# A two-layer graph network kernel: the one-hot tile and the projected sums move to PSUM

## The chip, the cores and the metric

The kernel runs on one core of one Trainium2 chip. The metric is the device time of one execution in microseconds (us). The core has five engines: TensorE (PE in the profile, PEld for its weight loads), VectorE (DVE), ScalarE (ACT), GpSimd (POOL) and SyncE (SP, which here only issues DMAs). All have their own instruction queue and run it in order; they meet at semaphores.

## The reference

There are 6250 nodes with 512 features and 106250 edges, sorted by destination node. Two layers are computed one after the other:

```python
def _L0_gnn_ref(x, weight, edge_weight, edge_src, edge_dst):
    support = jnp.matmul(x, weight)
    msgs = support[edge_src] * edge_weight[:, None]
    return jax.ops.segment_sum(msgs, edge_dst, num_segments=6250)

def _L1_gnn_ref(x, W, b, edge_weight, edge_src, edge_dst):
    support = x @ W
    msgs = support[edge_src] * edge_weight[:, None]
    agg = jax.ops.segment_sum(msgs, edge_dst, num_segments=6250)
    return jax.nn.relu(agg + b) + x

h = jnp.maximum(_layernorm(x, axis=-1), 0.0)
x = x + _L0_gnn_ref(h, L0_gnn_weight, edge_weight, src, dst)
h = jnp.maximum(_layernorm(x, axis=-1), 0.0)
x = x + _L1_gnn_ref(h, L1_gnn_W, L1_gnn_b, edge_weight, src, dst)
```

All tensors are float32. The kernel first sums the weighted rows of h over the edges and then multiplies the sums by the weight matrix, which is the same by linearity.

## The kernel before

**Stages.** First h is made for all nodes and stored to HBM as pairs of float16 (a high part and a remainder, 1024 values a row). Then each layer goes over the edges in 52 blocks of 16 chunks of 128 edges. A block has four groups (q = 0 to 3) of four chunks. After six blocks (LAG) the sums of the first tile of 128 nodes are complete, and from then on each block also finishes one tile, until all 49 tiles (TILES) are done. The first layer's end makes h for the second layer and stores it; the second layer can start only when that is in HBM.

**A group, engine by engine.**
- GpSimd gathers the 128 rows of each chunk from HBM by an indirect DMA (L451), four for each group, 1664 in all. It waits for the indices of the block (`s_idx`) and, ahead of each group, until TensorE has summed the group that used the same four row buffers before (`s_sum`; there are 16 row buffers, four groups).
- VectorE makes the one-hot matrix of the group in `make_hot`, three groups ahead: L934 compares `iota_w` with `relT` and writes `hot`, 128 x 168 bf16; L939 multiplies `hot` by the three parts of the edge weights in `w3` and writes `hot3`, 128 x 504 bf16.
- TensorE sums the group (`add_up`, L704: eight matmuls into bank q of PSUM). ScalarE copies the sum to SBUF (L602, `agg`). TensorE folds it with four float32 matmuls of two passes each (`fold_up`, L715) into bank 4 or 5, by turns; the fold of a group is queued behind the sum of the next one. VectorE adds the folded columns into `aggT` (`add_in`, L959), two groups later in its own order.

**A tile.** In a block that finishes a tile, ScalarE copies the tile of `aggT` to `stage` (L566), and TensorE projects it behind the fold of q = 1 (`project`, `product`, L686) into bank 6 or 7, by turns. VectorE takes the tile's finish in steps, one for each of q = 1, 2, 3, each behind that group's `make_hot` and `add_in`. In the first layer (`finish_first`), step 1 adds the residual and takes the moments (L889, L891, L894), step 2 makes the scale and shift (L897, L899), ScalarE applies them with Relu twice (L584, L585), and step 3 makes the remainder (L904) and the new x (L907). In the second layer (`finish_second`), step 1 adds the bias (L914) and step 2 makes the output (L920). SyncE loads and stores the tiles.

**Order.** The order on each engine is written out by hand: TensorE runs sum q, fold q - 1, and the projection behind q = 1; VectorE runs for each q L934, L939, L959 and then a step of the finish. The last two tiles of a layer are projected straight from `aggT` behind the layer's last add.

**A second form.** The functions also hold a general form for edge lists that don't fit the windows (`Else` branches); it isn't run with these inputs.

Of the kernel before, what the change touches and what calls it, by code (L numbers as in the profile page):

```python
# [23 lines left out]
def gnn_kernel(nc, x, src, dst, edge_weight, w_first, w_second, bias, out):  # L24
# [6 lines left out]
    N, D = x.shape  # L31
# [30 lines left out]
    with ctx:  # L62
# [55 lines left out]


        hot3 = part(4 * GC * P // 2).bitcast(bf16).rearrange("p (b c m) -> p b c m", b=4, c=GC)  # L120
        hot = part(2 * GC * WIN // 2).bitcast(bf16).rearrange("p (b c j) -> p b c j", b=2, c=GC)

        xt = part(3 * D).rearrange("p (b d) -> p b d", b=3)
        ht = part(3 * D).rearrange("p (b d) -> p b d", b=3)
        pair_words = part(3 * D)
# [23 lines left out]


        ps = ctx.enter_context(nc.psum_tensor("ps", [P, 8, D], f32))
        turned = [ps[:, 2 * k:2 * k + 2, :].rearrange("p a b -> p (a b)") for k in range(3)]


# [93 lines left out]
        def _(sp):  # L248
# [56 lines left out]

            def store_second(t, b):
                n0, n = whole(t)
                sp.wait_ge(s_out, t + 1)
                sp.dma_start(node_rows(out, t), out_t[0:n, b, :]).then_inc(s_ost[b], 16)

            for l in range(2):
# [178 lines left out]
        def _(act):  # L490
# [85 lines left out]
                act.activation(std[:, b, 0:1], mv[:, b, 0, 1:2], ACT.Sqrt, bias=eps[:, :],  # L576
                               scale=1.0 / SCALE ** 2).then_inc(s_std, 1)

            def relu_tile(n, b, stored):
                act.wait_ge(s_shift, n + 1)  # L580
                act.wait_ge(s_pair, START + n - 1)
                if stored is not None:
                    act.wait_ge(s_hst[b], stored)
                act.activation(ht[:, b, :], xt[:, b, :], ACT.Relu, bias=shift[:, b, 0:1], scale=rstd[:, b, 0:1])  # L584
                act.activation(pair[:, b, 0:D], xt[:, b, :], ACT.Relu, bias=shift[:, b, 0:1],  # L585
                               scale=rstd[:, b, 0:1]).then_inc(s_h, 1)

            act.sem_inc(s_evac, START)
            with act.If(flag == 1):
                for l in range(2):  # L590
                    def body(i, take=True, first=False, last=False):
                        for m in range(2):
                            bl = 2 * i + m
                            t = bl - LAG
                            n = l * TILES + t
                            if take and not (last and m):
                                stage_tile(n, m, t, START + l * GROUPS + GB * (bl - 1))
                            for q in range(GB):
                                g = l * GROUPS + bl * GB + q
                                act.wait_ge(s_sum, START + g + 1)  # L600
                                act.wait_ge(s_fold, START + g - 1)
                                act.activation(agg[:, q % 2, :], ps[:, q, :], ACT.Copy).then_inc(s_evac, 1)  # L602
                                if take and l == 0 and q == (0 if last and m else 1):
                                    std_tile(n, m)
                                    if not (last and m):
                                        clear(t)
                                if take and l == 0 and q == (1 if last and m else 2):
                                    relu_tile(n, m, None if first else 16 * (i - LAG // 2))
                                if last and (m, q) in ((0, 2), (1, 0)):

                                    stage_tile(n + 1, 1 - m, t + 1, START + l * GROUPS + GB * bl)

                    with act.Fori(0, LAG // 2) as i:
                        body(i, take=False)
                    body(LAG // 2, first=True)
                    with act.Fori(LAG // 2 + 1, BLOCKS // 2 - 1) as i:
                        body(i)
                    body(BLOCKS // 2 - 1, last=True)

                    n, t = l * TILES + TILES - 3, TILES - 3  # L620
                    if l == 0:
                        std_tile(n, 0)
                    act.sem_inc(s_stage, 2)
                    if l == 0:
                        relu_tile(n, 0, 16 * (PAIRS - 1))
                        std_tile(n + 1, 1)
                        relu_tile(n + 1, 1, 16 * (PAIRS - 1))
                        std_tile(n + 2, 2)
                        relu_tile(n + 2, 2, None)
                        clear(TILES - 4, 4)  # L630
            with act.Else():
                for l in range(2):
                    with act.Fori(0, CHUNKS) as c:
                        n = l * CHUNKS + c
                        act.wait_ge(g_sum, n + 1)
                        act.activation(agg[:, 1, :], ps[:, 0, :], ACT.Copy, scale=1.0 / SCALE).then_inc(g_msg, 1)

                    def gen_tile(t, b, stored, buf=None):
                        n = l * TILES + t
                        buf = b if buf is None else buf  # L640
                        act.dma_start(agg[:, 0, :], sum_dram[bass.ds(t * P, P), :]).then_inc(g_ld, 16)
                        act.wait_ge(g_tr, n + 1)
                        act.wait_ge(s_proj, START + n - 1)
                        act.activation(stage[:, b], ps[:, 4, :].rearrange("p (k n) -> p k n", k=KD), ACT.Copy
                                       ).then_inc(s_stage, 1)
                        if l == 0:
                            std_tile(n, buf)
                            relu_tile(n, buf, stored)

                    act.wait_ge(g_sc, 16 * CHUNKS * (l + 1))  # L650
                    for b in range(2):
                        gen_tile(b, b, None)
                    with act.Fori(1, TILES // 2) as j:
                        for b in range(2):
                            gen_tile(2 * j + b, b, 16 * j)
                    gen_tile(TILES - 1, 0, None, 2)
# [3 lines left out]
        def _(pe):  # L660
# [22 lines left out]
            def product(l, b, sums):  # L683
# [3 lines left out]
                                            start=(k == 0), stop=(k == KD - 1))  # L687
                last.then_inc(s_proj, 1)

            def project(l, n, b):  # L690
                pe.wait_ge(s_stage, n + 1)
                pe.wait_ge(s_x1, START + n - 1)
                product(l, b, lambda k: stage[:, b, k, :])

            with pe.If(flag == 1):
                for l in range(2):
# [13 lines left out]
                    def fold_up(bl, q):  # L710
                        g = l * GROUPS + bl * GB + q
                        pe.wait_ge(s_evac, START + g + 1)
                        pe.wait_ge(s_add, START + g - 1)
                        for k in range(KD):
                            last = nc.tensor.matmul(ps[:, 4 + q % 2, k * WIN:(k + 1) * WIN],  # L715
                                                    agg[:, q % 2, k * P:(k + 1) * P], fold[:, :],
                                                    start=True, stop=True)
                        last.then_inc(s_fold, 1)
# [20 lines left out]

                    for t in (TILES - 2, TILES - 1):  # L740
                        pe.wait_ge(s_add, START + (l + 1) * GROUPS)
                        pe.wait_ge(s_x1, START + l * TILES + t - 1)
                        product(l, t % 2, lambda k: aggT[:, k, t * P:(t + 1) * P])
            with pe.Else():
                for l in range(2):
# [24 lines left out]
        def _(dve):  # L770
# [109 lines left out]
            dve.sem_inc(s_add, START)  # L880
            dve.sem_inc(s_x1, START)
            dve.sem_inc(s_pair, START)

            def finish_first(n, b, buf, loaded, step):

                if step == 1:
                    dve.wait_ge(s_proj, START + n + 1)
                    dve.wait_ge(s_ld[0][buf], loaded)
                    nc.vector.tensor_tensor(xt[:, buf, :], xt[:, buf, :], ps[:, 6 + b, :], ALU.add).then_inc(s_x1, 1)  # L889
                    dve.wait_ge(s_x1, START + n + 1)  # L890
                    nc.vector.bn_stats(stats[:, buf, 0, :], xt[:, buf, :]).then_inc(s_bn, 1)  # L891
                    dve.wait_ge(s_bn, n + 1)
                    dve.sem_inc(s_aggr_go, 1)
                    nc.vector.bn_aggr(mv[:, buf, 0, :], stats[:, buf, 0, :]).then_inc(s_mv, 1)  # L894
# [7 lines left out]
                if step == 3:  # L902
# [2 lines left out]
                                            ALU.subtract).then_inc(s_lo, 1)  # L905

                    nc.vector.scalar_tensor_tensor(out=xt[:, buf, :], in0=ht[:, buf, :], scalar=1.0 / SCALE,  # L907
                                                   in1=xt[:, buf, :], op0=ALU.mult, op1=ALU.add).then_inc(s_pair, 1)

            def finish_second(n, b, buf, loaded, stored, step):  # L910
                if step == 1:
                    dve.wait_ge(s_proj, START + n + 1)
                    dve.wait_ge(s_wld, 48)
                    nc.vector.tensor_tensor(ht[:, buf, :], ps[:, 6 + b, :], bias_t, ALU.add).then_inc(s_x1, 1)  # L914
                if step == 2:
                    dve.wait_ge(s_x1, START + n + 1)
                    dve.wait_ge(s_ld[1][buf], loaded)
                    if stored is not None:
                        dve.wait_ge(s_ost[buf], stored)
                    nc.vector.scalar_tensor_tensor(out=out_t[:, buf, :], in0=ht[:, buf, :], scalar=0.0,  # L920
                                                   in1=xt[:, buf, :], op0=ALU.max, op1=ALU.add).then_inc(s_out, 1)

            def finish(l, n, b, buf, loaded, stored, steps=(1, 2, 3)):
# [24 lines left out]
            with dve.If(flag == 1):  # L948
# [4 lines left out]
                for l in range(2):  # L953
                    def add_in(bl, q, base):
# [1 line left out]
                        dve.wait_ge(s_fold, START + g + 1)  # L956
                        dve.wait_ge(s_add, START + g)
                        cols = aggT[:, :, bass.ds(base, WIN)]
                        nc.vector.tensor_tensor(cols, cols, ps[:, 4 + q % 2, 0:KD * WIN].rearrange(  # L959
                            "p (k j) -> p k j", k=KD), ALU.add).then_inc(s_add, 1)  # L960

                    def ending(t, step):
# [110 lines left out]
```

## Time and profile before

| | |
|---|---|
| median of 3 runs | 2295.85 us (2293.68 to 2299.18) |
| span of the profiled execution, first to last instruction | 2298.1 us |
| its own time | taken as the span; no other time is given for it |
| busy, TensorE | 1712.9 us |
| busy, GpSimd | 1701.0 us |
| busy, VectorE | 814.5 us |
| busy, ScalarE | 469.6 us |
| first gather of the first layer, last gather | 97.3 us, 2273.8 us |
| mean granted TensorE clock | 0.872 of full speed |

The page gives the busy time of each engine, the costliest groups of instructions by line, and what ended the idle time before them. The view of waits sums, for each line, whom it waited for. A view of one line gives the shortest, median and longest of its instructions. The view in order of time shows each instruction with its start and length, and in brackets the idle time before it. The view of stretches gives busy time and number of instructions in each stretch. A matmul's end is modelled, so a sum's end can lie a little past the next instruction's start.

### The profile page before, as it was taken

The numbers are of one execution on the slowest core, as the hardware profiler recorded it, in microseconds if no ns is written. First come the engines' busy times: TensorE is split into PE (matmuls) and PEld (weight loads), VectorE is DVE, ScalarE is ACT, GpSimd is POOL, SyncE is SP. The second block draws the span as 40 slices with busy tenths as digits, with TensorE's granted clock in tenths as the row PEclk, the third lists the DMA queues.
The fourth block names the chain that finished last, engine by engine and source line by source line (L and its number), as shares of the span: only waits on it lengthen the run. The fifth ranks groups of instructions, "written<-read, shape, count | busy, mean of one in ns | idle before, by whom it ended". The sixth has DMA issues, their size and how long they took to land.

```text
span 2298.1 us, 27933 instructions
## 1 busy us (share of the span) xinstructions
PE 1712.9 (75%) x7465; PEld 968.0 (42%) x7465; DVE 814.5 (35%) x2020; ACT 469.6 (20%) x810; POOL 1701.0 (74%) x1727
## 2 busy tenths in 40 slices
PE   1177877887788777887766778877888888777787
PEld 0044444444444444444433444444444445444443
DVE  8522334433433344334442232333332333323332
ACT  7411122222221222122221111111111111111111
POOL 6677777777777777777737777777777777777774
PEclk9977899888987899888986787999887888889999
DMA  8877778777777777777757777777777777777775
GB/s 306 272 206 204 231 243 244 233 234 239 237 233 243 242 244 233 241 241 241 241 164 217 204 224 222 233 231 232 223 229 233 233 229 225 224 232 232 232 230 164
DMA packets 185265, 529.82 MB, mean 231 GB/s; under 512 B 31354, under 2 KB 33844, under 8 KB 185242
## 3 DMA queue, kind: packets, MB, share of 16 engines
q0 software_dynamic: 133120, 436.31, 65.3%
q1 hardware_dynamic: 52122, 93.25, 11.4%
q8 instruction: 8, 0.13, 0.0%
q14 instruction: 15, 0.12, 0.0%
HBM read 478.24 MB, written 51.20 MB: 230 GB/s over the span
## 4 chain that ended last, share of the span: by engine, by line
PE 31%; POOL 26%; issue 21%; DMA 16%; DVE 4%; ACT 1%; DVEq 1%; SPq 1%; POOLq 0%; ACTq 0%
POOL rows L451 26%; PE ps L704 17%; DMA rows<-h_dram,idx_now 15%; PE ps L686 8%; PE ps L715 5%; DMA scratch<-in_x_dram 1%; DVE stats L790 1%; DVE scratch L808 1%; DVE scratch L934 0%; DVEq L974 0%; DVE scratch L939 0%; DMA h_dram<-scratch 0%; ACT wmat L504 0%; ACT scratch L602 0%; DVE stats L891 0%
## 5 line engine op out<-in xcount | busy, mean ns | idle before, releaser
L451 POOL DMA_INDIRECT rows<-h_dram,idx_now x1664 | 1641.9, 987 | 544.2 <-issue 504.4
L704 PE MATMUL ps<-rows,scratch 128*128 128x512 f16 x3328 | 969.3, 444 | 511.9 <-DMA rows<-h_dram,idx_now 466.5
L704 PEld LDWEIGHTS ps<-rows,scratch 128*128 128x128 bf16 x3328 | 346.5, 112 | 1014.7 <-issue 716.2
L602 ACT ACTIVATE scratch<-ps 128x512 f32<-128x512 f32 x416 | 246.7, 593 | 1474.7 <-PE ps L704 1474.6
L715 PEld LDWEIGHTS ps<-fold,scratch 128*128 128x128 f32 x3328 | 483.8, 211 | 84.9 <-issue 26.6
L715 PE MATMUL ps<-fold,scratch 128*128 128x42 f32 x3328 | 450.6, 290 | 10.2 <-ACT scratch L602 10.2
L939 DVE TENSOR_TENSOR scratch<-scratch,w 128x504 bf16<-128x504 bf16 x419 | 287.2, 685 | 468.3 <-PE ps L704 406.0
L686 PE MATMUL ps<-wmat,scratch 128*128 128x512 f32 x752 | 383.1, 656 | 0.3 <-ACT scratch L566 0.3
L686 PEld LDWEIGHTS ps<-wmat,scratch 128*128 128x128 f32 x752 | 150.6, 211 | 158.2 <-issue 157.8
L889 DVE TENSOR_TENSOR scratch<-scratch,ps 128x512 f32<-128x512 f32 x49 | 33.7, 688 | 465.8 <-PE ps L686 465.8
L959 DVE TENSOR_TENSOR aggT<-aggT,ps 128x168 f32 x416 | 135.6, 326 | 120.2 <-PE ps L715 113.1
L934 DVE TENSOR_TENSOR scratch<-iota_w,relT 128x168 bf16<-128x168 bf16 x419 | 138.1, 330 | 45.7 <-issue 44.0
L914 DVE TENSOR_TENSOR scratch<-ps,scratch 128x512 f32<-128x512 f32 x49 | 33.9, 692 | 339.3 <-PE ps L686 339.3
L576 ACT ACTIVATE std<-mv,eps 128x1 f32<-128x1 f32 x49 | 14.4, 294 | 294.5 <-DVE mv L894 294.5
L566 ACT ACTIVATE scratch<-aggT 128x512 f32 (+1 forms) x94 | 58.5, 622 | 1.2 <-DVE aggT L959 1.2
L373 POOL TENSOR_TENSOR scratch<-wmat,scratch 128x512 f16<-128x512 f32 x24 | 27.8, 1159 | 28.1 <-DVE scratch L814 28.1
L584 ACT ACTIVATE scratch<-scratch,shift,rstd 128x512 f32<-128x512 f32 x49 | 39.9, 814 | 21.0 <-DVE shift L899 20.6
L504 ACT ACTIVATE wmat<-scratch,shift,rstd 128x512 f32<-128x512 f32 x49 | 39.4, 804 | 12.1 <-DVE shift L802 12.0
L585 ACT ACTIVATE scratch<-scratch,shift,rstd 128x512 f16<-128x512 f32 x49 | 39.2, 799 | 0.0
L904 DVE TENSOR_TENSOR scratch<-scratch 128x512 f16<-128x512 f32 x49 | 33.9, 692 | 8.4 <-ACT scratch L585 7.8
L891 DVE BATCH_NORM_STATS2 stats<-scratch 128x6 f32<-128x512 f32 x49 | 34.1, 695 | 1.7
L920 DVE SCALAR_TENSOR_TENSOR scratch<-scratch 128x512 f32<-128x512 f32 x49 | 33.6, 685 | 0.1
(68 smaller groups left out, 290.8 us busy)
## 6 DMA issues: line engine op xcount, KB each, us to landing
rows<-h_dram,idx_now POOLq DMA_INDIRECT x1664, 3.7
scratch<-in_x_dram SPq DMA_DIRECT2D x24, 512.0 KB, 5.0
h_dram<-scratch SPq DMA_DIRECT2D x24, 512.0 KB, 3.7
scratch<-in_x_dram SPq DMA_DIRECT2D x48, 256.0 KB, 4.4
h_dram<-scratch SPq DMA_DIRECT2D x48, 256.0 KB, 3.4
y_dram<-scratch SPq DMA_DIRECT2D x48, 256.0 KB, 4.6
scratch<-y_dram SPq DMA_DIRECT2D x48, 256.0 KB, 5.0
out_dram<-scratch SPq DMA_DIRECT2D x48, 256.0 KB, 3.6
```

What stands on the lines that cost most here:

```text
L451: pool.indirect_dma_start(out=rows[:, k, :], out_offset=None, in_=h_dram[l][:, :], in_offset=bass.IndirectOffsetOnAxis(ap=idx_now[:, m, k: ...
L504: ins = act.activation(o, ln_x[:, b, i, :], ACT.Relu, bias=shift[:, b, i:i + 1], scale=rstd[:, b, i:i + 1])
L566: act.activation(stage[:, b], aggT[:, :, bass.ds(t * P, P)], ACT.Copy).then_inc(s_stage, 1)
L584: act.activation(ht[:, b, :], xt[:, b, :], ACT.Relu, bias=shift[:, b, 0:1], scale=rstd[:, b, 0:1])
L585: act.activation(pair[:, b, 0:D], xt[:, b, :], ACT.Relu, bias=shift[:, b, 0:1], scale=rstd[:, b, 0:1]).then_inc(s_h, 1)
L602: act.activation(agg[:, q % 2, :], ps[:, q, :], ACT.Copy).then_inc(s_evac, 1)
L686: last = nc.tensor.matmul(ps[:, 6 + b, :], sums(k), wmat[:, l, k, :], start=(k == 0), stop=(k == KD - 1))
L704: last = nc.tensor.matmul(ps[:, q, :], hot3[:, q, c, :], rows[:, q * GC + c, part_ * D:(part_ + 1) * D], start=(c == 0 and part_ == 0), st ...
L715: last = nc.tensor.matmul(ps[:, 4 + q % 2, k * WIN:(k + 1) * WIN], agg[:, q % 2, k * P:(k + 1) * P], fold[:, :], start=True, stop=True)
L934: nc.vector.tensor_tensor(hot[:, q % 2], iota_w[:, :].unsqueeze(1).to_broadcast([P, GC, WIN]), relT[:, bass.ds(c, GC)].unsqueeze(2).to_bro ...
L939: nc.vector.tensor_tensor(hot3[:, q, :, 0:3 * WIN].rearrange("p c (a j) -> p c a j", a=3), hot[:, q % 2].unsqueeze(2).to_broadcast([P, GC, ...
L959: nc.vector.tensor_tensor(cols, cols, ps[:, 4 + q % 2, 0:KD * WIN].rearrange("p (k j) -> p k j", k=KD), ALU.add).then_inc(s_add, 1)
```

## The change

The one-hot tile `hot` moves from SBUF (bf16) to bank 5 of PSUM, as float32. The folds have bank 4 alone, and each waits for the add of the group just before it. In the finish of a tile, the sum with the residual (first layer) or with the bias (second layer) is written back into the projection's own bank (6 or 7) instead of to SBUF, and the later steps, ScalarE's two included, read it there. So a projection waits until the tile that had its bank is finished. For that, `s_out` also starts at 8 (START).

```diff
-        hot = part(2 * GC * WIN // 2).bitcast(bf16).rearrange("p (b c j) -> p b c j", b=2, c=GC)
+        hot = ps[:, 5, 0:2 * GC * WIN].rearrange("p (b c j) -> p b c j", b=2, c=GC)
...
-                sp.wait_ge(s_out, t + 1)
+                sp.wait_ge(s_out, START + t + 1)
...
-            def relu_tile(n, b, stored):
+            def relu_tile(n, b, stored, bank=None):
+                bank = 6 + (b if bank is None else bank)
...
-                act.activation(ht[:, b, :], xt[:, b, :], ACT.Relu, bias=shift[:, b, 0:1], scale=rstd[:, b, 0:1])
-                act.activation(pair[:, b, 0:D], xt[:, b, :], ACT.Relu, bias=shift[:, b, 0:1],
+                act.activation(ht[:, b, :], ps[:, bank, :], ACT.Relu, bias=shift[:, b, 0:1], scale=rstd[:, b, 0:1])
+                act.activation(pair[:, b, 0:D], ps[:, bank, :], ACT.Relu, bias=shift[:, b, 0:1],
...
+            def bank_free(l, t):
+                if l == 0:
+                    pe.wait_ge(s_pair, START + t - 1)
+                else:
+                    pe.wait_ge(s_pair, START + TILES)
+                    pe.wait_ge(s_out, START + t - 1)
...
-                pe.wait_ge(s_x1, START + n - 1)
+                bank_free(l, n - l * TILES)
...
-                        pe.wait_ge(s_add, START + g - 1)
+                        pe.wait_ge(s_add, START + g)
...
-                            last = nc.tensor.matmul(ps[:, 4 + q % 2, k * WIN:(k + 1) * WIN],
+                            last = nc.tensor.matmul(ps[:, 4, k * WIN:(k + 1) * WIN],
...
-                    nc.vector.tensor_tensor(xt[:, buf, :], xt[:, buf, :], ps[:, 6 + b, :], ALU.add).then_inc(s_x1, 1)
+                    nc.vector.tensor_tensor(ps[:, 6 + b, :], xt[:, buf, :], ps[:, 6 + b, :], ALU.add).then_inc(s_x1, 1)
...
-                    nc.vector.bn_stats(stats[:, buf, 0, :], xt[:, buf, :]).then_inc(s_bn, 1)
+                    nc.vector.bn_stats(stats[:, buf, 0, :], ps[:, 6 + b, :]).then_inc(s_bn, 1)
...
-                                                   in1=xt[:, buf, :], op0=ALU.mult, op1=ALU.add).then_inc(s_pair, 1)
+                                                   in1=ps[:, 6 + b, :], op0=ALU.mult, op1=ALU.add).then_inc(s_pair, 1)
...
-                    nc.vector.tensor_tensor(ht[:, buf, :], ps[:, 6 + b, :], bias_t, ALU.add).then_inc(s_x1, 1)
+                    nc.vector.tensor_tensor(ps[:, 6 + b, :], ps[:, 6 + b, :], bias_t, ALU.add).then_inc(s_x1, 1)
...
-                    nc.vector.scalar_tensor_tensor(out=out_t[:, buf, :], in0=ht[:, buf, :], scalar=0.0,
+                    nc.vector.scalar_tensor_tensor(out=out_t[:, buf, :], in0=ps[:, 6 + b, :], scalar=0.0,
```

## Rows read from the trace of the kernel before

**Rows 1.** The page: busy time, share of the span and instructions of each engine.
```profile
PE 1712.9 (75%) x7465; PEld 968.0 (42%) x7465; DVE 814.5 (35%) x2020; ACT 469.6 (20%) x810; POOL 1701.0 (74%) x1727
```
**Rows 2.** Waits: engine and line, whom they waited for; us in total, times, longest.
```profile
POOL rows L451 <- issue: 504.4, 1561, 28.9
PE ps L704 <- DMA rows<-h_dram,idx_now: 466.5, 179, 47.5
...
POOL rows L451 <- PE ps L704: 21.3, 70, 0.3
```
**Rows 3.** Line L451: ns min/median/max, first and last start; DMA from issue to landing.
```profile
L451 POOL DMA_INDIRECT rows<-h_dram,idx_now x1664: 945/949/1470, 97.3 to 2273.8; - x185
...
DMA to landing us min/median/max: 3.4/3.7/5.8
```
**Rows 4.** Stretches, L451 alone: length, busy (number), granted clock, DMA share, GB/s.
```profile
97.00:215.00 118.00, 89.95 (x92) 0.81 0.73 211
...
1200.00:1320.00 120.00, 86.30 (x89) 0.71 0.71 203
...
sum 2164.00, POOL 1641.92; mean POOL 410.48
```
**Rows 5.** In order of time, at 413 and 1161 us: start, length, instruction [idle before].
```profile
413.16 0.68 DVE L907 SCALAR_TENSOR_TENSOR scratch<-scratch 128x512 f32<-128x512 f32 x1
413.21 1.46 POOL L451 DMA_INDIRECT rows<-h_dram,idx_now  x1 [0.30 <-issue]
...
1161.59 0.68 DVE L939 TENSOR_TENSOR scratch<-scratch,w 128x504 bf16<-128x504 bf16 x1
...
1161.93 1.16 POOL L451 DMA_INDIRECT rows<-h_dram,idx_now  x1 [0.30 <-issue]
```
**Rows 6.** In order of time, at 651 us, GpSimd and VectorE.
```profile
651.07 0.33 DVE L934 TENSOR_TENSOR scratch<-iota_w,relT 128x168 bf16<-128x168 bf16 x1 [0.92 <-issue]
651.16 1.06 POOL L451 DMA_INDIRECT rows<-h_dram,idx_now  x1 [0.30 <-issue]
```
**Rows 7.** In order of time, at 1532 us, GpSimd and VectorE.
```profile
1532.68 0.69 DVE L914 TENSOR_TENSOR scratch<-ps,scratch 128x512 f32<-128x512 f32 x1 [5.62 <-PE ps L686]
1532.74 0.95 POOL L451 DMA_INDIRECT rows<-h_dram,idx_now  x1 [0.30 <-issue]
```
**Rows 8.** Single lines of VectorE: number, ns min/median/max, first and last start.
```profile
L939 DVE TENSOR_TENSOR scratch<-scratch,w x419: 682/684/756, 92.7 to 2275.9; 128x504 bf16<-128x504 bf16 x140
...
L889 DVE TENSOR_TENSOR scratch<-scratch,ps x49: 681/689/690, 240.0 to 1194.0; 128x512 f32<-128x512 f32 x49
...
L904 DVE TENSOR_TENSOR scratch<-scratch x49: 684/693/694, 244.8 to 1198.0; 128x512 f16<-128x512 f32 x49
```
**Rows 9.** Stretch 550 to 1000 us: length, busy of PE, PEld, DVE, ACT, POOL; clock, DMA.
```profile
550.00:1000.00 450.00, 361.83 (x1564) 205.81 (x1563) 173.87 (x432) 109.09 (x196) 344.55 (x347) 0.86 0.79 239
```
**Rows 10.** In order of time, at 704 us, first layer, TensorE and VectorE.
```profile
704.57 1.89 PE L704 MATMUL ps<-rows,scratch 128*128 128x512 f16 x8
...
704.88 0.69 DVE L889 TENSOR_TENSOR scratch<-scratch,ps 128x512 f32<-128x512 f32 x1 [13.14 <-PE ps L686]
...
706.30 0.98 PE L715 MATMUL ps<-fold,scratch 128*128 128x42 f32 x8
...
707.75 0.32 DVE L959 TENSOR_TENSOR aggT<-aggT,ps 128x168 f32 x1
```
**Rows 11.** In order of time, at 1638 us, second layer, TensorE and VectorE.
```profile
1638.28 0.98 PE L715 MATMUL ps<-fold,scratch 128*128 128x42 f32 x8
...
1638.52 0.32 DVE L959 TENSOR_TENSOR aggT<-aggT,ps 128x168 f32 x1
...
1646.15 3.59 PE L704 MATMUL ps<-rows,scratch 128*128 128x512 f16 x8 [3.35 <-DMA rows<-h_dram,idx_now]
```
**Rows 12.** In order of time, the end of the second layer.
```profile
2279.92 1.94 PE L715 MATMUL ps<-fold,scratch 128*128 128x42 f32 x16
...
2281.04 0.33 DVE L959 TENSOR_TENSOR aggT<-aggT,ps 128x168 f32 x1 [3.40 <-PE ps L715]
```

More of the change, by code:

```diff
@@ L628, in _ @@
                         std_tile(n + 2, 2)
-                        relu_tile(n + 2, 2, None)
+                        relu_tile(n + 2, 2, None, 0)
                         clear(TILES - 4, 4)
@@ L647, in gen_tile @@
                             std_tile(n, buf)
-                            relu_tile(n, buf, stored)
+                            relu_tile(n, buf, stored, b)
                     act.wait_ge(g_sc, 16 * CHUNKS * (l + 1))
@@ L741, in _ @@
                         pe.wait_ge(s_add, START + (l + 1) * GROUPS)
-                        pe.wait_ge(s_x1, START + l * TILES + t - 1)
+                        bank_free(l, t)
                         product(l, t % 2, lambda k: aggT[:, k, t * P:(t + 1) * P])
@@ L882, in _ @@
             dve.sem_inc(s_pair, START)
+            dve.sem_inc(s_out, START)
             def finish_first(n, b, buf, loaded, step):
@@ L958, in add_in @@
                         cols = aggT[:, :, bass.ds(base, WIN)]
-                        nc.vector.tensor_tensor(cols, cols, ps[:, 4 + q % 2, 0:KD * WIN].rearrange(
+                        nc.vector.tensor_tensor(cols, cols, ps[:, 4, 0:KD * WIN].rearrange(
                             "p (k j) -> p k j", k=KD), ALU.add).then_inc(s_add, 1)
```

## The prediction

> **What bounds the kernel now.** I read the page first. TensorE is busy for 1712.9 us and GpSimd for 1701.0 us of a span of 2298.1 us [rows 1], so the share of busy time doesn't name the bound. The waits do [rows 2]. GpSimd issues the 1664 gathers, and nearly all of its idle time before them is "issue": 504.4 us in 1561 gaps, 0.3 us each but for one of 28.9 us between the layers. TensorE released it 70 times, in 21.3 us, never later than the 0.3 us that every gather has in front of it: in this execution GpSimd never stood waiting for a free row buffer. TensorE on the other hand waited 466.5 us for gathered rows. So GpSimd's issue of gathers sets the pace: each takes its own record plus 0.3 us, and 1664 of them with the start (first gather at 97.3 us), the gap between the layers and the tail make the span.
>
> The shortest gather takes 945 ns, the median 949, the longest 1470 [rows 3]. All of them together take 1641.9 us [rows 4]; at the median it would be 1664 x 0.949 = 1579.1 us, so **62.8 us** are lengthening. In the two stretches in which no tile is finished, 92 gathers take 89.95 us and 89 take 86.30: 2.6 and 1.8 us over the median. The other 58 us are in the rest.
>
> What lengthens them is seen in the order of time. The gather at 413.21 takes 1.46 us while VectorE runs L907 from 413.16 to 413.84 [rows 5]: 0.63 us of L907 were left when it started, and it is 0.51 us longer than the median. The one at 1161.93 starts with 0.34 us left of L939 and is 0.21 us longer. The one at 651.16 has 0.24 us left of L934 and is 0.11 us longer [rows 6]. In each the gather is longer by what was left of the VectorE instruction less about 0.125 us, and the trace has the same over L904 and L920. All five lines read two tensors in SBUF. The counterexample is L914, which reads ps and scratch [rows 7]: 0.63 us of it are left at 1532.74, and the gather takes 0.95. It has the size of L907, writes SBUF like it, and holds nothing. L889 (scratch and ps) and L891 (one SBUF input) are as harmless. So GpSimd, at a gather's start, is held by a VectorE instruction that reads two SBUF tensors.
>
> The Trainium skill ("SBUF — State Buffer", section "SBUF: two separate sides") names such a hold, on a read port that the two engines share, and says that whoever comes first keeps it for the whole instruction. If a gather kept it for its whole record, an L939 starting inside one would stretch by up to 0.9 us; the rows have L939 at 682 to 756 ns [rows 8], so here only VectorE's side lasts. By the rule taken word for word VectorE would lose time too, and no term below would change.
>
> **The change part by part.** *L939* (416 groups): its input hot moves to PSUM, w3 stays in SBUF. It becomes the form of L914. *L907 and L920* (49 each): one input in SBUF, the other now in ps, the form of L889. *L934* (416) writes PSUM but still reads iota_w and relT from SBUF, and *L904* (49) still reads ht and pair: both go on holding.
>
> How much of the 62.8 us belongs to which? If gather starts fall anywhere against VectorE's instructions, one of length d costs (d - 0.125)² / (2 x p), with p the time from gather to gather, 1.29 us before. L939 (0.684): 0.1215 us x 416 = 50.6. L907 and L920: 0.1215 x 98 = 11.9. L904 (0.693): 0.125 x 49 = 6.1. L934 (0.33): 0.0163 x 416 = 6.8. The sum is 75.4, the rows have 62.8, a factor of 0.83. The two stretches without tile work agree: 181 gathers are 45 groups, 4.4 us over 45 is 0.10 us for each pair of L934 and L939, and the formula gives 0.138 x 0.83 = 0.114. What goes is (50.6 + 11.9) x 0.83 = **52 us**; about 11 us stay. Bounds: if L934 and L904 hardly meet a gather start any more, all 62.8 go. If starts come to lie on them (phases shift once L939 no longer pushes starts to its end), L934 costs up to 0.205 us for each of 416, 85 us, and L904 0.57 x 49, 28 us. A third of that, 37 us in place of 11, is the worst that I count on. I take 52, nearest to the formula scaled to the rows, and keep 26 to 63 as ends.
>
> *PSUM as an operand.* Reading: L889 with ps takes 689 ns and L904 with SBUF alone 693 [rows 8]. Nothing. ScalarE's two Relu reads of ps instead of scratch are not on GpSimd's path. A VectorE write of f32 to PSUM is not in the trace; I bound it by 0.07 us either way, the difference between the quickest and the slowest L939 [rows 8]. It is hidden in any case: VectorE is busy 174 of 450 us [rows 9]. If nothing hid it, 416 x 0.07 is 29 us. The Trainium skill ("VectorE: DVE Perf Modes", section "The TRN2 errata") speaks against the change here: 120 cycles of fixed cost with a PSUM source, 58 with SBUF. By it each moved VectorE instruction would be 0.065 us longer and the sum below under 1 us worse; I go by the rows.
>
> *One fold bank instead of two.* The fold of group g now waits for the add (L959) of group g-1, before for that of g-2. Queued behind a waiting fold on TensorE is the next group's sum (L704), and that frees the row buffers which GpSimd fills. In a block that finishes a tile, this add sits on VectorE behind the finish step that waits for the projection. Read at 704 us [rows 10]: the sum after the projection starts at 704.57, the fold at 706.30; but VectorE starts L889 at 704.88 and comes to L959, after L891, L894, L934 and L939, only at 707.75 to 708.07. The fold will start at about 708.1, **1.8 us late**, in each of 46 such blocks of the first layer. In the second layer the step is one instruction (L914): the fold at 1638.28, the add to 1638.84 [rows 11], 0.6 us late. The next folds find their adds done, or late by some 0.2 us. What hides it is TensorE's slack. Between 550 and 1000 us it is busy 361.8 of 450 us while GpSimd issues 347 gathers, 21.7 blocks of 16 [rows 9]: a block takes 20.75 us, TensorE 16.7, idle 4.1. Afterwards a block takes 16 x 1.249 + 0.1 = 20.1 us. That leaves 3.4 us idle, of which the wait takes 1.8 (0.6). And GpSimd has its own reserve: a buffer is rewritten 12 gathers (15 us) after its group's last gather has started; less 3.7 us of landing [rows 3] and 1.9 of summing, about 9 us. If that cover were gone, the wait would cost 46 x 1.8 + 46 x 0.6 = 110 us.
>
> Nothing covers it at the end of each layer: the last two folds run on from 2279.92, 1.94 us for both, the first add at 2281.04 [rows 12]. With one bank the last fold starts after that add, at about 2281.5 instead of 2280.9, and with the handover its own add ends some 0.7 us later. Twice: **+1.5 us**.
>
> *Later freeing of the projection banks.* A projection waits for the finish (L907 or L920) of the tile two before, instead of its first step. In the loop that is two blocks, 40 us, back. In the last pair the L920 concerned runs between the last two adds, before either product [rows 12]. Nothing; exposed it would be one L920, 0.7 us. The layout of scratch, which moves by 168 words, and the semaphore's start: nothing, no engine gets an instruction for them in the loops.
>
> Sum, against the profiled execution, whose own time is its span: 2298.1 - 52 + 1.5 = 2247.6 us. The median of the three runs, 2295.85, lies 2.2 us below that span, so **2245 us**.
>
> **The rivals.** *A: L934 and L904 inherit the holds.* With L939 harmless, the 37 us above stay instead of 11: 2271; I count what ends between 2257 and 2276. For it: L934 has a fixed place behind L939, so its phase isn't random. Against: the landing varies from 3.4 to 5.8 us [rows 3]. Chance 0.09.
> *B: L939 still holds*, because of its bf16 output or of w3, and the main part of the change does nothing. Only L907 and L920 stop, 11.9 x 0.83 = 10 us: 2287. Against: L914 writes SBUF too and reads an SBUF tensor beside ps. Chance 0.04.
> *C: TensorE becomes the bound in part*, since its remaining 1.6 us in the first layer are an average: 46 blocks at 20.6 instead of 20.1 us give back 23 us: 2268. For it: the slack is halved. Against: the 9 us of buffers even out single blocks. Chance 0.06.
> *D: slower than before.* The 1.8 us of the fold wait leave TensorE idle behind each projection, and its clock falls there: a sum at the lower clock takes 3.59 us [rows 11] instead of 1.89 [rows 10]. With two such sums 16.7 + 1.8 + 3.4 = 21.9 us in each of 46 blocks, 1.15 over today's 20.75, is +53 us, less 26 gained in the second layer, + 1.5: 2324. It decides once TensorE's work and waits in a block pass 20.75 us. Against: idle time in a block falls from 4.1 to 3.4 us, the wait included. Chance 0.03.
> *E: no change*, the lengthening coming back as gaps between gathers: 2297. Nothing in the rows is for it. Chance 0.02.
>
> **How the numbers follow.** The forecast has 0.76; its own range is 2233 (all 62.8 us go) to 2257. The whole range reaches into the nearer half of A and C: **2233 to 2267**. 0.2% (4.6 us) is about what a measurement of this kernel can tell from no change. Faster: the forecast with A, B and C, 0.95, less 0.01 for a worse end of C; same 0.02; slower 0.04.
>
> **What would show it.** Right: L451's total near 1590 us with a median still of 949 ns; starts inside L939, L907 and L920 at 0.95 us; long gathers only over L934 and L904; folds (L715) that wait for L959 by about 1.8 us (0.6 in the second layer) in tile blocks; GpSimd's waits for TensorE still at 0.3. Wrong: starts over L939 that are still long (B), many over L934 (A), or waits of GpSimd for L704 beyond 0.3 us (C, D). If starts over L934 come out short too, the count of SBUF inputs isn't the rule, and the time is near 2234.

## The result, and the profile after

The changed kernel takes **2247.2 us**, the median of 4 runs (2245.5 to 2249.3), against 2296.1 before; the ratio is 0.9776, with a 95% interval of 0.9758 to 0.9794. The forecast was 2245 us. The profiled execution has a span of 2243.9 us and took 2245.5, so it lies 54.2 us below the span of before. The medians are only 48.8 us apart: the profiled execution of before was slower than its median, and this one is faster than its own.

The lines have moved: the gather is now L450, the sum L711, the fold L722, its add L967; on VectorE the compare is L942, the multiply L947, the remainder L912, the new x L915, the output L928.

The page after, busy time of each engine, to be read beside [rows 1]:
```profile
PE 1711.2 (76%) x7465; PEld 958.6 (43%) x7465; DVE 822.9 (37%) x2020; ACT 470.9 (21%) x810; POOL 1642.4 (73%) x1727
```
GpSimd has 58.6 us less, the others have what they had. The waits after, as in [rows 2] (us in total, times, longest):
```profile
POOL rows L450 <- issue: 502.0, 1543, 32.4
...
PE ps L711 <- DMA rows<-h_dram,idx_now: 326.0, 152, 47.4
PE ps L722 <- DVE aggT L967: 128.5, 139, 1.8
...
POOL rows L450 <- PE ps L711: 28.3, 93, 0.3
```
GpSimd still never waits longer than 0.3 us for TensorE, so it still sets the pace. TensorE has the new wait of its folds, 128.5 us in 139 times; its wait for gathered rows fell from 466.5 us to 326.0. The slack paid for the new wait and for the faster pace.

The gather's own line, then stretches of it (columns as in [rows 3, 4]; the two stretches without tile work are the first and the third):
```profile
L450 POOL DMA_INDIRECT rows<-h_dram,idx_now x1664: 942/946/1459, 96.4 to 2217.4; - x185
```
```profile
97.00:210.00 113.00, 85.59 (x91) 0.83 0.74 215
210.00:1140.00 930.00, 705.22 (x739) 0.88 0.81 246
1176.00:1290.00 114.00, 85.92 (x91) 0.78 0.73 213
1290.00:2218.00 928.00, 702.30 (x742) 0.89 0.78 235
```
All 1664 gathers take 1583.4 us. At their median of 946 ns it would be 1574.2, so 9.2 us of lengthening are left of 62.8. The first stretch is 85.59 - 91 x 0.946 = -0.5 us over its median: nothing is held there.

In order of time, gathers that start inside a VectorE instruction with one input in PSUM, in the kernel after:
```profile
352.03 0.68 DVE L947 TENSOR_TENSOR scratch<-ps,w 128x504 bf16<-128x504 f32 x1 [0.23 <-DVE ps L942]
352.19 0.95 POOL L450 DMA_INDIRECT rows<-h_dram,idx_now  x1 [0.31 <-issue]
...
507.07 0.68 DVE L915 SCALAR_TENSOR_TENSOR scratch<-scratch,ps 128x512 f32<-128x512 f32 x1
507.40 0.94 POOL L450 DMA_INDIRECT rows<-h_dram,idx_now  x1 [0.30 <-issue]
...
1359.86 0.68 DVE L928 SCALAR_TENSOR_TENSOR scratch<-ps,scratch 128x512 f32<-128x512 f32 x1
1359.90 0.94 POOL L450 DMA_INDIRECT rows<-h_dram,idx_now  x1 [0.30 <-PE ps L711]
```
With 0.52, 0.35 and 0.64 us of the instruction left, all three gathers are short, where before they would have been 0.2 to 0.5 us longer. Over the two that still read two SBUF tensors they are long as before:
```profile
469.22 0.34 DVE L942 TENSOR_TENSOR ps<-iota_w,relT 128x168 f32<-128x168 bf16 x1 [0.69 <-issue]
469.31 1.06 POOL L450 DMA_INDIRECT rows<-h_dram,idx_now  x1 [0.30 <-issue]
...
483.08 0.69 DVE L912 TENSOR_TENSOR scratch<-scratch 128x512 f16<-128x512 f32 x1
483.18 1.42 POOL L450 DMA_INDIRECT rows<-h_dram,idx_now  x1 [0.30 <-issue]
```
Counted over the whole trace, each gather under the VectorE instruction that started last before it and was still running: 99 gathers start inside L942 and are longer by 4 us together, 20 inside L912 by 6 us; 225 start inside L947 and lose nothing.

The fold's wait in a block that finishes a tile, kernel after, as in [rows 10]:
```profile
477.71 1.89 PE L711 MATMUL ps<-rows,scratch 128*128 128x512 f16 x8
478.01 0.70 DVE L897 TENSOR_TENSOR ps<-scratch,ps 128x512 f32<-128x512 f32 x1 [6.29 <-PE ps L686]
...
480.89 0.32 DVE L967 TENSOR_TENSOR aggT<-aggT,ps 128x168 f32 x1
...
481.36 1.06 PE L722 MATMUL ps<-fold,scratch 128*128 128x42 f32 x8 [1.77 <-DVE aggT L967]
```
The fold waits 1.77 us for the add, as long as was read off before. The end of the second layer, as in [rows 12]:
```profile
2221.68 1.90 PE L711 MATMUL ps<-rows,scratch 128*128 128x512 f16 x8 [1.51 <-DMA rows<-h_dram,idx_now]
2223.42 0.98 PE L722 MATMUL ps<-fold,scratch 128*128 128x42 f32 x8
2224.54 0.33 DVE L967 TENSOR_TENSOR aggT<-aggT,ps 128x168 f32 x1 [3.29 <-PE ps L722]
2225.01 1.06 PE L722 MATMUL ps<-fold,scratch 128*128 128x42 f32 x8 [0.61 <-DVE aggT L967]
2226.21 0.33 DVE L967 TENSOR_TENSOR aggT<-aggT,ps 128x168 f32 x1 [0.74 <-PE ps L722]
2226.59 8.83 PE L686 MATMUL ps<-wmat,aggT 128*128 128x512 f32 x16 [0.52 <-DVE aggT L967]
```
The two folds no longer run on. From the end of the last sum (2223.58) to the first product it is 3.01 us; and the two products behind take 8.83 us.

The account of the 54.2 us between the two spans: lengthening of gathers -53.6; their median 946 instead of 949 ns, 1664 x 3 ns, -5.0; the gap between the layers +3.5 (32.4 against 28.9); the tail from the last gather's start +2.2 (26.5 against 24.3); the first gather starts 0.9 earlier; the other gaps -0.4.

### The profile page after: what moved, and what is told of

The parts are those of the page before. It is cut to its first block, busy times and chain, and to the rows that moved or that the text cites. A ratio compares the mean times of both kernels' runs of the same rounds, so it can differ in the third digit from the quotient of the medians.

```text
span 2243.9 us, 28006 instructions
## 1 busy us (share of the span) xinstructions
PE 1711.2 (76%) x7465; PEld 958.6 (43%) x7465; DVE 822.9 (37%) x2020; ACT 470.9 (21%) x810; POOL 1642.4 (73%) x1727
## 4 chain that ended last, share of the span: by engine, by line
PE 30%; POOL 28%; issue 21%; DMA 12%; DVE 6%; DVEq 1%; ACT 1%; SPq 0%; POOLq 0%; ACTq 0%
POOL rows L450 27%; PE ps L711 16%; DMA rows<-h_dram,idx_now 12%; PE ps L686 7%; PE ps L722 7%; DVE aggT L967 1%; DVE ps L942 1%; DVE stats L899 1%; DVE ps L897 1%; DVE stats L797 1%; DVE scratch L815 1%; DMA scratch<-in_x_dram 1%; DVE scratch L947 0%; DMA h_dram<-scratch 0%; ACT wmat L503 0%
## 5 line engine op out<-in xcount | busy, mean ns | idle before, releaser
L450 POOL DMA_INDIRECT rows<-h_dram,idx_now x1664 | 1583.4, 952 | 547.3 <-issue 502.0
L711 PE MATMUL ps<-rows,scratch 128*128 128x512 f16 x3328 | 957.9, 441 | 337.8 <-DMA rows<-h_dram,idx_now 326.0
L711 PEld LDWEIGHTS ps<-rows,scratch 128*128 128x128 bf16 x3328 | 349.6, 112 | 822.7 <-issue 553.0
L722 PEld LDWEIGHTS ps<-fold,scratch 128*128 128x128 f32 x3328 | 483.8, 213 | 240.3 <-ACT scratch L602 122.6
L722 PE MATMUL ps<-fold,scratch 128*128 128x42 f32 x3328 | 465.4, 294 | 132.7 <-DVE aggT L967 128.5
L947 DVE TENSOR_TENSOR scratch<-ps,w 128x504 bf16<-128x504 f32 x419 | 286.0, 683 | 415.3 <-PE ps L711 359.4
L686 PE MATMUL ps<-wmat,scratch 128*128 128x512 f32 x752 | 368.2, 635 | 0.0
L967 DVE TENSOR_TENSOR aggT<-aggT,ps 128x168 f32 x416 | 135.3, 325 | 222.2 <-PE ps L722 213.0
L897 DVE TENSOR_TENSOR ps<-scratch,ps 128x512 f32<-128x512 f32 x49 | 34.1, 696 | 369.5 <-PE ps L686 369.5
L922 DVE TENSOR_TENSOR ps<-ps,scratch 128x512 f32<-128x512 f32 x49 | 34.3, 699 | 340.6 <-PE ps L686 340.6
L942 DVE TENSOR_TENSOR ps<-iota_w,relT 128x168 f32<-128x168 bf16 x419 | 144.3, 344 | 32.9 <-issue 32.7
L584 ACT ACTIVATE scratch<-ps,shift,rstd 128x512 f32<-128x512 f32 x49 | 38.1, 777 | 21.0 <-DVE shift L907 21.0
L585 ACT ACTIVATE scratch<-ps,shift,rstd 128x512 f16<-128x512 f32 x49 | 37.7, 769 | 0.0
L912 DVE TENSOR_TENSOR scratch<-scratch 128x512 f16<-128x512 f32 x49 | 34.0, 694 | 5.7 <-ACT scratch L585 1.0
L899 DVE BATCH_NORM_STATS2 stats<-ps 128x6 f32<-128x512 f32 x49 | 34.3, 699 | 1.7
L928 DVE SCALAR_TENSOR_TENSOR scratch<-ps,scratch 128x512 f32<-128x512 f32 x49 | 33.5, 684 | 0.1
```

Source lines behind the costliest of these rows:

```text
L450: pool.indirect_dma_start(out=rows[:, k, :], out_offset=None, in_=h_dram[l][:, :], in_offset=bass.IndirectOffsetOnAxis(ap=idx_now[:, m, k: ...
L686: last = nc.tensor.matmul(ps[:, 6 + b, :], sums(k), wmat[:, l, k, :], start=(k == 0), stop=(k == KD - 1))
L711: last = nc.tensor.matmul(ps[:, q, :], hot3[:, q, c, :], rows[:, q * GC + c, part_ * D:(part_ + 1) * D], start=(c == 0 and part_ == 0), st ...
L722: last = nc.tensor.matmul(ps[:, 4, k * WIN:(k + 1) * WIN], agg[:, q % 2, k * P:(k + 1) * P], fold[:, :], start=True, stop=True)
L897: nc.vector.tensor_tensor(ps[:, 6 + b, :], xt[:, buf, :], ps[:, 6 + b, :], ALU.add).then_inc(s_x1, 1)
L899: nc.vector.bn_stats(stats[:, buf, 0, :], ps[:, 6 + b, :]).then_inc(s_bn, 1)
```

## The experiments

The theory: a VectorE instruction that reads two SBUF tensors holds a gather that starts inside it, for what is left of it less 0.125 us; GpSimd paces, so that is the kernel's time; and the fold's wait is hidden but for the ends. Each kernel was timed against the kernel before on its own chip, whose median was 2298.2 us for the first four, 2294.6 for the next four and 2298.7 for the last. So the ratios are what to compare (after: 0.9776). "Lengthening" is the gathers' total less 1664 times their median.

| kernel | time | ratio, 95% interval | gathers, us | lengthening |
|---|---|---|---|---|
| before | 2296.1 | 1 | 1641.9 | 62.8 |
| after | 2247.2 | 0.9776 (0.9758 to 0.9794) | 1583.4 | 9.2 |
| one fold bank alone | 2300.9 | 1.0013 (1.0002 to 1.0025) | 1638.3 | 64.2 |
| one-hot in PSUM, one fold bank | 2257.7 | 0.9833 (0.9803 to 0.9864) | 1593.3 | 19.1 |
| sums in their bank alone | 2289.4 | 0.9965 (0.9951 to 0.9979) | 1629.6 | 55.4 |
| after, f32 one-hot in SBUF | 2292.5 | 0.9969 (0.9950 to 0.9988) | 1626.2 | 52.1 |
| after, extra multiply, SBUF | 2278.2 | 0.9922 (0.9896 to 0.9949) | 1612.8 | 38.6 |
| after, extra multiply, PSUM | 2246.2 | 0.9785 (0.9754 to 0.9816) | 1583.8 | 9.6 |
| after, column numbers in PSUM | 2240.4 | 0.9763 (0.9734 to 0.9792) | 1577.6 | 3.5 |
| after, two fold banks | 2239.4 | 0.9756 (0.9727 to 0.9785) | 1584.0 | 9.9 |
| no holds at all | 2238.1 | 0.9735 (0.9721 to 0.9749) | 1578.2 | -0.9 |

**One fold bank alone.**
```diff
-                        pe.wait_ge(s_add, START + g - 1)
+                        pe.wait_ge(s_add, START + g)
...
-                            last = nc.tensor.matmul(ps[:, 4 + q % 2, k * WIN:(k + 1) * WIN],
+                            last = nc.tensor.matmul(ps[:, 4, k * WIN:(k + 1) * WIN],
```


> The kernel before with one change: both folds of a pair of groups use bank 4, and each waits for the add of the group just before. Theory (GpSimd paces, TensorE's slack hides the wait): the gathers keep their total near 1642 us, the folds wait some 130 us for the adds, and only the ends of the layers are longer: 2298 to 2302 us against 2296. Rival (the fold wait costs time in the loop): GpSimd waits for sums beyond 0.3 us, and the time rises by up to 110 us.

2300.9 us, 3 us more than the kernel before on its chip. Its waits:
```profile
PE ps L704 <- DMA rows<-h_dram,idx_now: 382.9, 170, 47.5
PE ps L715 <- DVE aggT L959: 127.7, 139, 1.8
POOL rows L451 <- PE ps L704: 24.1, 79, 0.3
```
The folds wait 127.7 us, and only 3 reach the end. The rest comes off TensorE's wait for rows, and GpSimd's waits stay at 0.3 us.

**The two halves of the change.** The first has the kernel before with `hot = ps[:, 5, ...]` and one fold bank; the second only the writes and reads of banks 6 and 7 in the finish, the two Relus and the projection's waits, with `hot` bf16 in SBUF and two fold banks.

> The kernel before with the one-hot tile as f32 in bank 5 and one fold bank; the sums of a tile's finish stay in SBUF as before. Theory (a VectorE instruction with two SBUF tensors holds the start of a gather): gathers over the multiply of the one-hot take 0.95 us, those over the finish steps stay long; the gathers' total falls by about 42 us, the ends cost 2 to 6: near 2258 us. Rival (the holds move to other instructions): total of the gathers above 1620 us, time above 2275.

> The kernel before with only the projected sums kept in banks 6 and 7; the one-hot tile stays bf16 in SBUF and the folds keep two banks. Theory: only gathers over the last step of a finish become short. By lengths and counts scaled to the trace that is 10 us, by the starts that fall on these two instructions in the trace of before about 20 us: 2276 to 2286 us, and no longer ends. Rival (the gain of the change came from the multiply alone): 2296.

The one-hot in PSUM gives 1.67%, 38 us; the lengthening falls by 43.7 us, with 42 expected. The sums alone give 0.35%, 8 us, less than either of the two figures, and 2289.4 us lies outside the expected 2276 to 2286: no gather is long over L915 or L928 any more, but the lengthening falls by 7.4 us only. Counted as above, the gathers that start inside these two cost 19 us before; but the 195 that start inside the multiply cost 40 us before, and here 228 cost 54. The holds aren't additive: taking some away shifts where the other starts fall. The two halves, 38 and 8 us, add up to 5 us less than the whole, 51 us by its ratio, which is within the intervals.

**Place or type of the operand.** The changed kernel with one line different:
```diff
-        hot = ps[:, 5, 0:2 * GC * WIN].rearrange("p (b c j) -> p b c j", b=2, c=GC)
+        hot = part(2 * GC * WIN).rearrange("p (b c j) -> p b c j", b=2, c=GC)
```


> The changed kernel with its f32 one-hot tile placed in SBUF instead of PSUM bank 5; all else is the changed kernel's. Theory (what counts is where the two inputs lie): gathers that start over the multiply are long again by what is left of it less 0.125 us; about 42 us come back: near 2288 us. Rival (what counts is that the input is f32 and not bf16): gathers stay at 0.95 us and the time at 2247.

2292.5 us: nearly all of the gain is gone, and the lengthening is 42.9 us above that of after, where 42 were expected. In order of time:
```profile
391.25 0.68 DVE L947 TENSOR_TENSOR scratch<-scratch,w 128x504 bf16<-128x504 f32 x1 [0.23 <-DVE scratch L942]
391.34 1.41 POOL L450 DMA_INDIRECT rows<-h_dram,idx_now  x1 [0.30 <-issue]
```
The instruction has the types and the length of the changed kernel's, only its input is in SBUF; 0.59 us are left of it and the gather is 0.46 longer. Place counts, type doesn't.

**A hold added.** The changed kernel with one more VectorE instruction in each group; its output is used by nobody.
```diff
+                dve.wait_ge(s_extra, START + g)
+                nc.vector.tensor_tensor(spare[:, 0], spare[:, 1], spare[:, 1], ALU.mult).then_inc(s_extra, 1)
```
In its twin the first input is `ps[:, 5, 336:504].unsqueeze(1).to_broadcast([P, 3, 168])`.

> The changed kernel with one more VectorE multiply per group, 128x504 f32, behind the one-hot's: both inputs are a tile of zeros in SBUF, and nobody waits for its output. Theory: it holds gathers as the multiply did before the change, and 416 of them add 0.1215 x 416 x 0.83 = 42 us to the gathers: near 2289 us. Rival (VectorE's load or its semaphores delayed GpSimd, not the input's place): the same time as the next kernel, whose extra multiply is as long.

> The same extra multiply of 128x504 f32 per group, but its first input is read from unused columns of PSUM bank 5 (168 columns three times). Theory: no gather is held; the time stays that of the changed kernel, 2247 us, within 5 us, though VectorE has 285 us more to do. Rival (VectorE's load): about 2289 like its twin.

The extra instruction is L958 in both, of the same length. The SBUF one, then its twin:
```profile
373.88 0.67 DVE L958 TENSOR_TENSOR scratch<-scratch 128x504 f32<-128x504 f32 x1
373.92 1.45 POOL L452 DMA_INDIRECT rows<-h_dram,idx_now  x1 [0.30 <-issue]
```
```profile
424.10 0.67 DVE L958 TENSOR_TENSOR scratch<-ps,scratch 128x504 f32<-128x504 f32 x1
424.14 0.95 POOL L452 DMA_INDIRECT rows<-h_dram,idx_now  x1 [0.30 <-issue]
```
The extra instructions with a PSUM input cost nothing (2246.2 us), the same with two SBUF inputs 32 us (2278.2). The sign and the mechanism are as expected, the size is not: 29 us of lengthening against 42. The extra one has a fixed place behind the multiply (L952 in these two kernels), so starts don't fall on it at random: 200 gathers start within its record, where random starts would give 0.67 / 1.25 x 416 = 223, and they cost 0.15 us each, where random ones would cost 0.22. The twin shows a second thing. In it the folds wait longer for the adds, since those stand behind one more instruction:
```profile
PE ps L724 <- DVE aggT L974: 185.8, 142, 2.4
POOL rows L452 <- PE ps L713: 32.9, 108, 0.3
```
57 us more of that wait and no change in time: TensorE isn't the bound even then.

**The compare's hold.** Its first input, the column numbers, copied once into free columns of bank 5:
```diff
-                nc.vector.tensor_tensor(hot[:, q % 2], iota_w[:, :].unsqueeze(1).to_broadcast([P, GC, WIN]),
+                nc.vector.tensor_tensor(hot[:, q % 2], iota_p.unsqueeze(1).to_broadcast([P, GC, WIN]),
```


> The changed kernel with the row of column numbers also in PSUM (42 free columns of bank 5), so that the compare of the one-hot reads one SBUF and one PSUM tensor. Theory: its 4 us of holds go, only those of the remainder step (6 us) stay: gathers' total near 1579 us, 2243 us. Rival (the compare's holds are of another kind, as it writes PSUM): no change at 2247.

2240.4 us; by the ratio it is 3 us less than after, whose interval overlaps that of after. The time alone doesn't settle it, but the lengthening does: it falls from 9.2 to 3.5 us, and none of the 85 gathers that start inside the compare is long.

**Two fold banks again.**
```diff
-                    ps[:, q, :], hot3[:, q, c, :],
+                    ps[:, q % 2, :], hot3[:, q, c, :],
...
-                            last = nc.tensor.matmul(ps[:, 4, k * WIN:(k + 1) * WIN],
+                            last = nc.tensor.matmul(ps[:, 4 - 2 * (q % 2), k * WIN:(k + 1) * WIN],
```


> The changed kernel with two fold banks again (4 and 2): the groups' sums use two banks, 0 and 1, instead of four. Theory: TensorE's 128 us of waits for the adds vanish, the loop keeps its pace, and the ends of the layers lose what the change added there (the gap between the layers 32.4 to about 29 us, the tail 26.5 to about 24.5): 2241 to 2243 us. Rival (the ends were longer by chance): 2247, ends unchanged.

2239.4 us; no fold waits for an add any more, and TensorE waits 464.1 us for rows. The ratio is 4.6 us lower than after's, with overlapping intervals. The gap between the layers is 30.0 us as expected. The tail is 28.8, longer and not shorter: in this execution the granted clock fell during the last sum and the products (2.82 and 9.34 us). It is also the slowest of the four, 2248.6 us against 2238 to 2240 for the others, so its trace doesn't show where the 4.6 us come from. For the tail this kernel alone decides nothing.

**No holds at all.** Two fold banks, column numbers in PSUM, and the tile's h in bank 3:
```diff
-                act.wait_ge(s_pair, START + n - 1)
+                act.wait_ge(s_pair, START + n)
...
-                act.activation(ht[:, b, :], ps[:, bank, :], ACT.Relu, bias=shift[:, b, 0:1], scale=rstd[:, b, 0:1])
+                act.activation(ps[:, 3, :], xt[:, b, :], ACT.Relu, bias=shift[:, b, 0:1], scale=rstd[:, b, 0:1])
...
-                    nc.vector.tensor_tensor(pair[:, buf, D:2 * D], ht[:, buf, :], pair[:, buf, 0:D],
+                    nc.vector.tensor_tensor(pair[:, buf, D:2 * D], ps[:, 3, :], pair[:, buf, 0:D],
```


> The changed kernel with every VectorE instruction of the loops left with at most one SBUF tensor input: the row of column numbers for the compare in bank 5, the tile's h in bank 3 (so the new x is summed in SBUF again, and each Relu waits until the tile before is finished); the groups' sums use banks 0 and 1, the folds banks 4 and 2. Theory: no gather is held, their total falls by the 10 us still left to about 1575 us, and the ends are as short as with two fold banks, which were 2239 us in all: 2229 to 2232 us. Rival (holds are not additive, others take their place, or the later Relu delays the stores at the end of the first layer): 2238 to 2245 us.

2238.1 us on a chip where the kernel before takes 2298.7: ratio 0.9735, the best of all, 0.4% below the change. In microseconds it misses the expected 2229 to 2232 and is just inside the rival's range. As a ratio, 2229 to 2232 of 2296 is 0.971 to 0.972, at the low end of the interval or below it, while a further 10 us off 0.9776 would be 0.9733. So the time doesn't choose between the two; the gathers do:
```profile
L451 POOL DMA_INDIRECT rows<-h_dram,idx_now x1664: 942/949/1123, 97.0 to 2210.4; - x185
```
The longest is 1123 ns instead of 1459, no gather is held by an instruction of VectorE, and their total is what 1664 times the median makes. That median is 949 ns, as in the kernel before, where the nine other kernels have 946; it is worth 5 us. What decides between the two wasn't found: this kernel also ran on a chip that none of the other experiments used.

## Why the prediction was right, and where it was off

*GpSimd's issue of gathers sets the pace*: shown. Gaps stay at 0.3 us in all eleven kernels, and the time follows the gathers' total.

*Who holds a gather*: shown. Moving one input in or out of SBUF switches the hold off (after) and on again (f32 one-hot in SBUF, extra multiply). The rule cited ahead from the Trainium skill ("SBUF — State Buffer", section "SBUF: two separate sides") agrees in who blocks. Its other half, that a gather which comes first blocks VectorE, was dismissed too early: "only VectorE's side lasts" holds for the instructions with two SBUF inputs, but not for all of VectorE. From the kernel after:
```profile
432.58 0.95 POOL L450 DMA_INDIRECT rows<-h_dram,idx_now  x1 [0.30 <-issue]
433.11 0.42 DVE L954 COPY idx_now<-idxT 128x16 int32 x1
433.18 0.58 DVE L942 TENSOR_TENSOR ps<-iota_w,relT 128x168 f32<-128x168 bf16 x1
```
L954 copies the next block's indices from SBUF to SBUF, mostly in 168 ns. The 25 copies that start 526 to 761 ns into a gather's record all end with that record, up to 251 ns late. The compare behind such a copy shows as up to 577 ns instead of 335, and it does so too in the kernels where it has one SBUF input (546 with the column numbers in PSUM, 574 with no holds at all). In none of the kernels is a multiply with two SBUF inputs longer by more than about 80 ns, and then it starts within some 50 ns of a gather's start. The copies lose about 3 us of VectorE's time in all, which isn't on the path.

*The sum of 52 us*: 53.6 measured, in part by luck. In the trace of before, counted by starts, the multiply's holds cost 40 us (42 by the formula), those of L907 and L920 19 us (10 by the formula), L904 3 and L934 1.5. So nearly 60 us went with the change; but then more starts fell on the compare and the remainder, which had cost 4 us together and cost 10 after. The forecast had 9 us too little on L907 and L920 and left out the 6 us that came back, and the two nearly cancel. The formula takes starts at random, and they aren't: they depend on the holds before them. For the extra multiply it was 13 us too high.

*PSUM as an operand costs nothing on VectorE*: L947 takes 683 ns (684 before), L928 684 (684). Writes to PSUM, which no row of before had, cost 8 ns: L942 335 instead of 327 (328 with the same f32 output in SBUF), L897 697 instead of 689. The 65 ns, an estimate from the fixed costs that the Trainium skill ("VectorE: DVE Perf Modes", section "The TRN2 errata") gives, don't show; the measurement decides. ScalarE gains by reading PSUM: L584 takes 777 ns instead of 814.

*The fold's wait*: 1.66 to 1.77 us in 42 of the first layer's blocks, 1.8 predicted; 0.6 us at most in the second layer, 0.6 predicted; hidden in the loop, as one fold bank alone and the PSUM twin show.

*The step that missed is the term for the ends*, +1.5 us in the text; the pair of traces has +5.7. The 0.7 us for each end is right: from last sum to product it is 2.29 us in seven of eight ends with two fold banks, and 3.01 in eleven of fourteen with one (4.6 in the others). Left out was the clock behind it. In the kernel with the sums alone changed (two banks), then in the changed kernel, the stretches with the two last products (busy of PE, PEld, DVE, ACT, POOL; granted clock, DMA share, GB/s):
```profile
2270.00:2278.00 8.00, 7.25 (x18) 2.96 (x16) 2.14 (x5) 0.00 (x0) 0.00 (x0) 1.00 0.18 68
```
```profile
2226.00:2236.00 10.00, 8.90 (x17) 3.53 (x16) 2.26 (x4) 0.00 (x0) 0.00 (x0) 0.83 0.15 54
```
With one bank TensorE stands idle for 0.61 and 0.52 us instead of 0.52 alone, and part of the products runs at 1.2 instead of 2.4 GHz. They take 7.13 us in every end of the two-bank kernels but the last of one (9.34), and 8.8 to 9.4 in 12 of the 14 ends of the one-bank kernels. That is 1.7 us for each end. The last sum of the first layer also ran at the lower clock (3.30 instead of 1.90 us); with the 0.7 us twice these make 6.2 us, of which 5.7 show. That the wait causes the fall is inferred from this count, and part of it speaks against: in four of the 12 slow ends, the changed kernel's first layer among them, the last sum ahead of the wait was slow already (2.3 to 3.6 us), which the wait can't explain. No kernel changed only the idle time there, so it stays open.

The forecast span was 2247.6 us, the profiled one is 2243.9: the ends +4.2, the holds -1.6, the gathers' median -5.0 (the prediction had it stay at 949 ns), the start and the other gaps -1.3. The median of the runs lies 3.3 us above that span, where that of before lay 2.0 us below its own, and so ends 2.2 us above the forecast. No rival came true; L934 and L904 took over some holds as in rival A, but at 10 us and not at 37.

## What to carry to other kernels

When GpSimd issues DMAs back to back, look at the spread of its issue instructions (here 945 to 1470 ns) beside what VectorE runs at their start. Each VectorE instruction with two SBUF inputs that still has more than about 0.125 us to run there is a stall, and one input in PSUM removed it at no cost to VectorE (8 ns where the output moved too). Check where the bank for it comes from: a lost double buffer is free where the engine that waits has slack, and shows where a chain runs alone, at the ends; in 12 of 14 such ends here a lower clock came on top of the wait itself.

## What the runs showed of the hardware that was not expected

A gather is held only by what is left of the VectorE instruction beyond 0.125 to 0.13 us at its start (0.136 where that instruction writes PSUM), and never by one that starts later; so one instruction holds one gather at most. The other way round a gather held a copy from SBUF to SBUF (L954) to the end of its own record, but not the instructions with two SBUF inputs. VectorE's write to PSUM takes 8 ns more than to SBUF at 168 and at 512 elements. A gather's median lay at 949 ns in two kernels and at 946 in nine, which over 1664 gathers is 5 us, as much as some of the steps measured here.
